# Scores of a graph attention without a mask product, and its output jobs in other steps

### What does this kernel compute?

```python
def gat_layer(x, graph, W, b):
    h = x @ W
    s = jnp.einsum('bnd,bmd->bnm', h, h) * graph
    s = jnp.where(s == 0.0, NEG_INF, s)
    a = jax.nn.softmax(s, axis=2)
    return jnp.einsum('bnm,bmd->bnd', a, h) + b
heads = jax.vmap(lambda W, b: gat_layer(flow_x, graph, W, b))(Wh, bh)
H, B, N, D = heads.shape
cat = jnp.moveaxis(heads, 0, 2).reshape(B, N, H * D)
x = jax.nn.leaky_relu(cat, negative_slope=0.01)
out = gat_layer(x, graph, W_out, b_out)
return jax.nn.leaky_relu(out, negative_slope=0.01)
...
x = _layernorm(x + _L1_gnn_ref(x, adj, ...), axis=-1)
```

### Which lines change?

The mask, its product on TensorE and the constants for it are gone. All eight tiles of the turned adjacency hold the huge number, and each tile gets a magnitude pass and an exponential of its negative on ScalarE. In the output jobs, the steps behind the normalised rows are other ones: VectorE forms 0.01 times the rows plus the residual, ScalarE the positive part times 0.99, VectorE adds the two and sums; the mean, the variance and the final scale and shift are on ScalarE, in portions spread over the slots, with one more small product on GpSimd. `last_s` has three buffers. For the last job, VectorE subtracts the maximum, TensorE sums into all partitions of `extra`, and VectorE inverts and normalises straight from PSUM, without stores and loads. The core of the diff:

```diff
+LAG_SUB_LAST = 10
+SQUARED_AT = {1: (0, 1, 2, 3), 2: (4, 5), 3: (6, 7)}
+SCALED_AT = {0: (0, 1), 2: (2, 3), 4: (4, 5), 5: (6, 7)}
...
-                nc.vector.scalar_tensor_tensor(out=turned[:, t], in0=junk[:], scalar=NEAR_ONE if t % 2 else LARGE, in1=turned[:, t],
+                nc.vector.scalar_tensor_tensor(out=turned[:, t], in0=junk[:], scalar=LARGE, in1=turned[:, t],
...
+        def wait_shifted(eng, g):
+            if g < TILES - NT:
+                eng.wait_ge(s_sub, g + 1)
+            else:
+                eng.wait_ge(s_lsub, g + 1 - (TILES - NT))
...
-                if t == 2 and 0 <= j - 3 < JOBS:
+                if t == 2 and 0 <= j - 3 < JOBS - 1:
                     store_recip(j - 3)
-                if t == (5 if is_late(j - 3) else 3) and 0 <= j - 3 < JOBS:
+                if t == (5 if is_late(j - 3) else 3) and 0 <= j - 3 < JOBS - 1:
                     spread_recip(j - 3)
-                if t == 6 and is_out(j - 2):
+                if t == 6 and is_out(j - 2) and j - 2 < JOBS - 1:
                     store_sums_two(j - 2 - HEADS)
-                if t == 7 and is_out(j - 2):
+                if t == 7 and is_out(j - 2) and j - 2 < JOBS - 1:
                     load_sums_two(j - 2 - HEADS)
...
-                if t == 1 and is_out(j + 1):
+                if t == 4 and is_out(j + 1):
...
-                    wait(sp, s_fr, i)
+                    wait(sp, s_fu, i)
                     sp.dma_start(x1_b[:].rearrange("p t c -> p (t c)"), x1_dram[i]).then_inc(s_x1, 16)
-                if t == 2 and is_out(j - 5):
-                    i = j - 5 - HEADS
+                if t == 5 and is_out(j - 6):
+                    i = j - 6 - HEADS
                     sp.wait_ge(s_fz, NT * (i + 1))
-                    sp.dma_start(out[i].rearrange("(t p) c -> p t c", p=P), last_s[:, i % 2]).then_inc(s_store, 16)
-            sp.wait_ge(s_store, 16 * B)
+                    sp.dma_start(out[i].rearrange("(t p) c -> p t c", p=P), last_s[:, i % 3]).then_inc(s_store[i % 3], 16)
...
-                                            x_turned[part(a), n % 2], start=True, stop=(t % 2 == 0))
-                if t % 2 == 1:
-                    pe.wait_ge(s_far, 1)
-                    pe.wait_ge(s_mask, 1)
-                    for a in range(2):
-                        for k in range(2):
-                            last = nc.tensor.matmul(scores[part(k), g % 2, half(a)], far[:, part(k)],
-                                                    mask[:, t // 2, half(a)], start=False, stop=True)
+                                            x_turned[part(a), n % 2], start=True, stop=True)
...
+                            if j == JOBS - 1:
+                                last = nc.tensor.matmul(extra[part(a)], ones[:, 0:C], place(g + k)[:, half(a)],
+                                                        start=(t + k == 0), stop=(t + k == NT - 1))
+                                continue
...
+                wait_shifted(act, g)
                 nc.scalar.activation(place(g), place(g), ACT.Abs).then_inc(s_abs, 1)
             def exp_tile(g):
-                if g % 2 == 1:
-                    act.wait_ge(s_sub, g + 1)
-                    nc.scalar.activation(place(g), place(g), ACT.Exp).then_inc(s_exp, 1)
-                else:
-                    act.wait_ge(s_abs, g // 2 + 1)
-                    nc.scalar.activation(place(g), place(g), ACT.Exp, scale=-1.0).then_inc(s_exp, 1)
+                act.wait_ge(s_abs, g + 1)
+                nc.scalar.activation(place(g), place(g), ACT.Exp, scale=-1.0).then_inc(s_exp, 1)
...
-            def out_sloped(i):
-                act.wait_ge(s_row, i + 1)
-                act.wait_ge(s_out1, HEADS)
-                wait(act, s_fq, NT * i)
-                nc.scalar.activation(fin[:].rearrange("p (a k) c -> p a k c", a=2),
-                                     small[:, 0].rearrange("p (k a c) -> p a k c", a=2, c=C), ACT.Copy,
-                                     scale=SLOPE).then_inc(s_fs, 1)
-            def out_squares(i):
-                act.wait_ge(s_fn, i + 1)
-                for t in range(NT):
-                    nc.scalar.activation(fin[:, t], last_s[:, i % 2, t], ACT.Square, bias=stat[:, i % 2, 1, t:t + 1],
+            def out_positive(i):
+                if i == 0:
+                    act.wait_ge(s_eps, 1)
+                act.wait_ge(s_fu, i + 1)
+                nc.scalar.activation(small[:, 0], small[:, 0], ACT.Relu, scale=1.0 - SLOPE).then_inc(s_fs, 1)
+            def out_squares(i, parts):
+                if parts[0] == 0:
+                    act.wait_ge(s_ft, i + 1)
+                    nc.scalar.activation(stat[:, i % 2, 1], stat[:, i % 2, 0], ACT.Copy, scale=-1.0 / C).then_inc(s_fn, 1)
+                    act.wait_ge(s_fn, i + 1)
+                    wait(act, s_fq, NT * i)
+                for t in parts:
+                    nc.scalar.activation(fin[:, t], last_s[:, i % 3, t], ACT.Square, bias=stat[:, i % 2, 1, t:t + 1],
                                          accum_out=stat[:, i % 2, 2, t:t + 1]).then_inc(s_fq, 1)
+                if parts[-1] < NT - 1:
+                    return
+                act.wait_ge(s_fq, NT * (i + 1))
+                nc.scalar.activation(stat[:, i % 2, 3], stat[:, i % 2, 2], ACT.Identity, scale=1.0 / C,
+                                     bias=eps[:]).then_inc(s_fv, 1)
+            def out_scaled(i, parts):
+                act.wait_ge(s_fb, i + 1)
+                for t in parts:
+                    nc.scalar.activation(last_s[:, i % 3, t], last_s[:, i % 3, t], ACT.Identity,
+                                         scale=stat[:, i % 2, 3, t:t + 1], bias=stat[:, i % 2, 1, t:t + 1]
+                                         ).then_inc(s_fz, 1)
...
-                if 0 <= j - 2 < JOBS and t == 6:
+                if 0 <= g - LAG_ABS < TILES:
+                    abs_tile(g - LAG_ABS)
+                if 0 <= g - LAG_EXP < TILES:
+                    exp_tile(g - LAG_EXP)
+                if 0 <= j - 2 < JOBS - 1 and t == 6:
                     copy_mixed(j - 2)
                     if is_out(j - 2):
                         copy_sums(j - 2 - HEADS)
...
-                if 0 <= g - LAG_ABS < TILES and (g - LAG_ABS) % 2 == 0:
-                    abs_tile(g - LAG_ABS)
-                if 0 <= g - LAG_EXP < TILES:
-                    exp_tile(g - LAG_EXP)
...
-                if 0 <= g - LAG_SUB < TILES:
+                if 0 <= g - LAG_SUB < TILES - NT:
...
+                    pool.wait_ge(s_fp, i + 1)
+                    nc.gpsimd.tensor_tensor(stat[:, i % 2, 1], stat[:, i % 2, 1], stat[:, i % 2, 3],
+                                            ALU.mult).then_inc(s_fb, 1)
...
-                    nc.vector.tensor_tensor(sums[:], sums_two[:, 0], sums_two[:, 1], ALU.add).then_inc(s_two, 1)
+                    nc.vector.reduce_sum(sums[:], sums_two[:].rearrange("p k n -> p n k"), AX_X).then_inc(s_two, 1)
...
-            def out_leaky(i):
+            def out_part(i):
+                dve.wait_ge(s_row, i + 1)
+                dve.wait_ge(s_x1, 16 * (i + 1))
+                wait(dve, s_store[i % 3], 16 * (i // 3))
+                nc.vector.scalar_tensor_tensor(out=last_s[:, i % 3].rearrange("p t c -> p (t c)"), in0=small[:, 0],
+                                               scalar=SLOPE, in1=x1_b[:].rearrange("p t c -> p (t c)"), op0=ALU.mult,
+                                               op1=ALU.add).then_inc(s_fu, 1)
+            def out_sums(i):
                 dve.wait_ge(s_fs, i + 1)
-                nc.vector.tensor_tensor(fin[:].rearrange("p (a k) c -> p a k c", a=2),
-                                        small[:, 0].rearrange("p (k a c) -> p a k c", a=2, c=C),
-                                        fin[:].rearrange("p (a k) c -> p a k c", a=2), ALU.max).then_inc(s_fm, 1)
-            def out_sums(i):
-                dve.wait_ge(s_fm, i + 1)
-                dve.wait_ge(s_x1, 16 * (i + 1))
-                wait(dve, s_store, 16 * (i - 1))
-                nc.vector.tensor_tensor(last_s[:, i % 2], fin[:], x1_b[:], ALU.add).then_inc(s_fr, 1)
+                row = last_s[:, i % 3].rearrange("p t c -> p (t c)")
+                nc.vector.tensor_tensor(row, small[:, 0], row, ALU.add).then_inc(s_fr, 1)
                 dve.wait_ge(s_fr, i + 1)
-                nc.vector.reduce_sum(stat[:, i % 2, 0], last_s[:, i % 2], AX_X).then_inc(s_ft, 1)
-                dve.wait_ge(s_ft, i + 1)
-                nc.vector.tensor_scalar(stat[:, i % 2, 1], stat[:, i % 2, 0], -1.0 / C, None, ALU.mult).then_inc(s_fn, 1)
-            def out_variance(i):
-                dve.wait_ge(s_fq, NT * (i + 1))
-                nc.vector.tensor_scalar(stat[:, i % 2, 3], stat[:, i % 2, 2], 1.0 / C, EPS, ALU.mult,
-                                        ALU.add).then_inc(s_fv, 1)
-            def out_scaled(i):
-                dve.wait_ge(s_fp, i + 1)
-                for t in range(NT):
```

(112 more changed lines are left out.)

### What does the profiler show before the change?

The page is one execution under the profiler, slowest core; times in us unless marked ns, Lnnn a source line. Parts: engine busy times, 40 slices in busy tenths (PEclk is TensorE's granted clock), DMA queues, the critical chain, the costliest instruction groups (busy, mean ns, idle before and its releaser), DMA issues.

```text
span 1735.7 us, 22563 instructions
## 1 busy us (share of the span) xinstructions
PE 1629.7 (94%) x7658; PEld 593.0 (34%) x7658; DVE 1571.9 (91%) x2134; ACT 1106.8 (64%) x1351; POOL 1505.3 (87%) x719
## 2 busy tenths in 40 slices
PE   6996799999999999999999999999999999998872
PEld 5884233333333333333333333333333332222210
DVE  4855999999999999999999999999999999889964
ACT  4101377777777777777777677777777766666663
POOL 2522599999999999999999999999999999887873
PEclk8998999999999999999999999999999999999986
DMA  7023011111111111111111111111111112222211
GB/s 174 1 65 93 25 38 44 38 49 51 44 38 38 50 38 50 47 48 38 38 50 38 50 42 52 38 38 44 46 47 43 46 38 72 66 72 81 62 50 49
DMA packets 87367, 88.13 MB, mean 51 GB/s; under 512 B 58610, under 2 KB 61234, under 8 KB 87252
## 3 DMA queue, kind: packets, MB, share of 16 engines
q1 hardware_dynamic: 85204, 84.94, 16.7%
q0 software_dynamic: 320, 1.05, 0.2%
q10 hardware_dynamic: 1728, 0.69, 0.2%
HBM read 79.44 MB, written 7.21 MB: 50 GB/s over the span
## 4 chain that ended last, share of the span: by engine, by line
PE 69%; DVE 7%; issue 5%; POOL 4%; DMA 4%; ACT 2%; SPq 0%; POOLq 0%; DVEq 0%
PE scores L838 27%; PE mixed L865 23%; PE scores L845 7%; DVE junk L1213 3%; POOL ring L1094 3%; PE small L823 3%; PE extra L900 3%; PE small L886 3%; DVE ring L1217 1%; PE small L909 1%; DMA recip_b<-recip_scratch 1%; DMA recip_scratch<-recip 1%; PE extra L873 1%; DVE last_s L1181 1%; DMA max_b<-max_scratch 1%
## 5 line engine op out<-in xcount | busy, mean ns | idle before, releaser
L1094 POOL TENSOR_TENSOR ring<-ring,max_b 128x1024 f32<-128x1024 f32 x576 | 1349.1, 2383 | 57.7 <-DMA max_b<-max_scratch 57.2
L1213 DVE CUSTOM_DVE_ANT_0 junk<-scores,graph 128x1024 bf16<-128x1024 f32 x576 | 701.2, 1217 | 55.9 <-PE scores L838 46.8
L1217 DVE SCALAR_TENSOR_TENSOR ring<-scores,graph_turned 128x1024 f32<-128x1024 f32 x576 | 703.1, 1221 | 0.0
L838 PE MATMUL scores<-x_turned,y 64*128 64x512 f32 x2304 | 636.7, 632 | 26.9 <-DVE ring L1217 25.2
L865 PE MATMUL mixed<-ring,x_rows 128*64 128x512 f32 x2304 | 551.7, 599 | 15.7 <-ACT ring L986 14.9
L981 ACT ACTIVATE ring<-ring 128x1024 f32<-128x1024 f32 x288 | 303.9, 1055 | 119.3 <-POOL ring L1094 117.6
L838 PEld LDWEIGHTS scores<-x_turned,y 64*128 64x128 f32 x2304 | 185.1, 185 | 396.7 <-issue 270.8
L989 ACT ACTIVATE ring<-ring 128x1024 f32<-128x1024 f32 x288 | 301.1, 1045 | 0.0
L986 ACT ACTIVATE ring<-ring 128x1024 f32<-128x1024 f32 x288 | 300.6, 1044 | 0.0
L865 PEld LDWEIGHTS mixed<-ring,x_rows 128*64 128x64 f32 x2304 | 162.2, 138 | 244.4 <-issue 150.8
L845 PE MATMUL scores<-mask,far 128*64 128x512 fp8e4 x1152 | 180.7, 394 | 0.0
(11 more groups left out here) (129 smaller groups left out, 849.3 us busy)
## 6 DMA issues: line engine op xcount, KB each, us to landing
max_b<-max_scratch SPq DMA_DIRECT2D x72, 512.0 KB, 3.7
recip_b<-recip_scratch SPq DMA_DIRECT2D x144, 128.0 KB, 2.9
graph<-in_adj SPq DMA_DIRECT2D x16, 512.0 KB, 4.4
y<-h_scratch SPq DMA_DIRECT2D x32, 128.0 KB, 4.3
x_scratch<-rows SPq DMA_DIRECT2D x8, 256.0 KB, 2.8
x_rows<-x_scratch SPq DMA_DIRECT2D x16, 128.0 KB, 2.4
sum_scratch<-mixed_s SPq DMA_DIRECT2D x128, 2.0 KB
h_scratch<-h_acc SPq DMA_DIRECT2D x8, 256.0 KB, 2.0
```

What stands on the lines that cost most here:

```text
L838: last = nc.tensor.matmul(scores[:, g % 2, half(a)], y[part(a), j % 2, t * P:(t + 1) * P], x_turned[part(a), n % 2], start=True, stop=(t % ...
L1094: nc.gpsimd.tensor_tensor(place(g), place(g), max_b[:, j % 2], ALU.subtract).then_inc(s_sub, 1)
L1213: nc.vector.tensor_tensor_reduce(out=junk[:], in0=scores[:, g % 2], in1=graph[:, t], scale=1.0, scalar=LOWEST, op0=ALU.mult, op1=ALU.max, ...
L1217: nc.vector.scalar_tensor_tensor(out=place(g), in0=scores[:, g % 2], scalar=TINY, in1=turned[:, t], op0=ALU.add, op1=ALU.mult).then_inc(s_ ...
```

### How long did it take before?

| | before |
|---|---|
| median of three runs | 1739.47 us |
| profiled execution | 1737.51 us, span 1735.7 us |
| TensorE (PE) busy | 1629.7 us, 94% |
| VectorE (DVE) busy | 1571.9 us, 91% |
| GpSimd (POOL) busy | 1505.3 us, 87% |
| ScalarE (ACT) busy | 1106.8 us, 64% |
| mask product (L845) | 1152 matmuls, 180.7 us busy |
| mean granted TensorE clock | 0.977 |

### Did it help?

Faster: a run takes 2.6% less time than it did.

The changed kernel takes 1693.07 us (median of four, 1691.29 to 1695.28) against 1739.35 us for the kernel before on the same chips: ratio 0.9735, interval 0.9716 to 0.9754, or 46.3 us less.

What follows compares the result with a forecast made beforehand. It took TensorE, GpSimd and VectorE as nearly full in the heads, and VectorE as fullest in the output jobs. Gains of 6 + 12 + 10 + 6 = 34 us gave 1705 us, range 1682 to 1730 us.

Steps and rivals of the forecast that it cites:

- Heads, 6 us forecast: Heads: removing the mask product, about 2.5 us a job of TensorE, was expected to save 6 us, 36 us at the very most.
- GpSimd would stop the gain soon: Heads: removing the mask product frees only TensorE; GpSimd still fills 97% of the 1300 us stretch.
- the waits for the spread maximum, which stay: Heads: waits for the spread maximum were taken to remain, holding the expected gain to 6 us of at most 36 us.
- ScalarE fits in the heads: Heads: four magnitude passes add 4.2 us a job to ScalarE's 14.4 us, 18.6 of 20.2 us, with little slack.
- The way to a slower kernel that was named: Heads: ScalarE falls behind the ring, jobs grow 0.7 us, heads lose 45 us, ending at 1756 us; slower had chance 0.10.
- Output jobs, 12 us forecast: Output jobs: a job falls from 25 to about 23 us, 12 us over the six that carry output steps.
- VectorE relieved of small steps: Output jobs: final scaling (5.1 us a job) and other small steps move, taking some 7 us a job off VectorE.
- 2 us for each of six jobs: Output jobs: the gain per job, from 25 to about 23 us, counted over the six that carry output steps.
- Tail, 10 and 6 us forecast: Tail: 10 us from the last job's sums through normalising, and 6 us from moving the last eight shifts to VectorE.
- Two VectorE steps from PSUM should take 3 us: Tail: the last job's path from sums to the end of normalising falls from 13 us to 3 us, gaining 10 us.
- The 6 us for moving the last eight subtractions to VectorE: Tail: the shifts go from 2429 ns on GpSimd to some 1.2 us on VectorE; ScalarE's sixteen passes then bound them.

### Why was the prediction right in range and wrong in its terms?

The forecast was 1705 us, 34 us less; measured was 1693.07 us, 46.3 us less. The main cause is the rebuilding of the output jobs and of the last job: with the mask product put back and all else changed, the kernel took 1707.46 us against 1740.77 us, 33.3 of the 46.3 us. The removal of the mask product brings the rest, in the heads. By itself it brings only 6.7 us (1734.04 against 1740.77 us): the heads gain 14.6 us, and the old output jobs and the tail give back 10.8 us, for a reason that the runs do not separate.

- **Heads, 6 us forecast, 18.4 us in the trace.** That TensorE was full, and that GpSimd would stop the gain soon, was right: after the change GpSimd is busy 640.00 of 640 us in the middle of the heads, and with half of its normalising left out the kernel took 1665.31 us. The step that failed is "the waits for the spread maximum, which stay": of 640 us GpSimd was idle for 9.7 us before, 9.4 of them for that transfer, and for 0.0 us after. The wait was room that a slower engine left, not a price of the transfer. Times 64 jobs, 0.3 us each is 19 us.
- **ScalarE fits in the heads: right.** Without the magnitude passes of odd tiles a head job stayed at 19.9 us. The way to a slower kernel that was named, ScalarE falling behind in the heads, did not come; where ScalarE's passes do cost is behind the heads, 8.5 us (1684.57 us without those of odd tiles).
- **Output jobs, 12 us forecast, 19.9 us in the trace.** The mechanism, VectorE relieved of small steps, held: the final scaling put back on VectorE alone took the kernel to 1702.91 us, 9.8 us more, though it relieved ScalarE. The term that was mis-sized is 2 us for each of six jobs. The gain is not spread so: from one job's first gated tile to the next job's (for the last job, to its last tile), the last three of the eight output jobs went from 28.5, 29.3 and 25.9 us to 25.1, 24.2 and 19.4 us, 15 of the 19.9 us. Only these three hold a final scaling, and with it back on VectorE they took 13.9 us more. The prediction counted busy time moved off VectorE, and did not see that much of it was waiting: the step that turns the sums into means, eight numbers a partition, took 1493 ns on average beside GpSimd and 171 alone, because it ended only when GpSimd's subtraction did.
- **Tail, 10 and 6 us forecast, 4.4 us in the trace.** "Two VectorE steps from PSUM should take 3 us", a figure given without a row for it, failed: the inversion of 128x512 is 3.35 us by itself, the product 0.7 us, and 3.3 us of the job before come ahead of them, so the way from the last product to the normalised rows fell from 13.5 to 7.4 us, by 6.1 and not 10. The 6 us for moving the last eight subtractions to VectorE did not come. They took 1.2 us there, as forecast, all but one; but with them back on GpSimd the kernel still took 1693.35 us, since ScalarE is full there (36.33 of 37 us). That stretch, from the last gated tile to the last exponential, even grew from 35.0 to 36.9 us. The magnitude passes lengthened it: it is 32.0 us with the mask product back, and 31.6 us without the passes of odd tiles.

So two terms were too small, by 20 us together, and the tail was too large by 12 us. That these errors partly cancelled is luck. With 1.1 us from the start, and 2.4 us between the profiled executions and the medians, the time came out some 12 us below the forecast.

### What carries over to other kernels?

A wait of an engine that is nearly full can be slack behind the full one, as the 9.7 us here were: before calling it a cost that stays, ask whether it would shrink when the full engine is relieved. When an engine that is 90% busy has short instructions that take many times their fastest time, look at what its neighbour does at the moment they end; then it can be worth moving them to another engine, or giving them an operand from PSUM, whatever their busy time says. And a change with two halves is not the sum of their gains: the magnitude passes were free in the heads and cost 8.5 us behind them, where ScalarE is the fullest engine.

### What did the runs show of the hardware that was not expected?

Short VectorE instructions on SBUF data paid by the place where they stood more than by their number. In the kernel before, eight scalings of 128x64 in a row took 3.7 us where one of them met a GpSimd subtraction (three jobs), 6.0 and 5.8 us where two did, and 1.8 us where GpSimd was idle; set in pairs over several slots, they took 1064 ns each, 8.5 us for eight. A scaling that took long ended 48 to 55 ns behind the end of a GpSimd instruction in both kernels, and the longest, 2420 ns, is about the length of one GpSimd subtraction (2.37 us). The profile shows this waiting as busy time of VectorE. Adds of 128x512 with one operand in PSUM took 679 to 693 ns, with GpSimd at work beside them or not. VectorE's inversion of 128x512 from PSUM took 3348 ns, where its adds of that shape took 683 ns.
